# Sliding-window scores transposed on TensorE and exponentiated out of PSUM in a two-layer gated attention kernel

**Profiler page.** One profiled execution on the slowest core, in us unless ns is written; L12 is line 12 of the kernel. 1 busy time (PEld: TensorE's weight loads), 2 busy tenths in 40 slices (PEclk: granted clock), 3 DMA queues, 4 the chain that ended last, 5 costly groups with the idle time before them and its releaser, 6 DMA issues.

```text
span 373.7 us, 12654 instructions
## 1 busy us (share of the span) xinstructions
PE 290.3 (78%) x4683; PEld 247.0 (66%) x4683; DVE 250.9 (67%) x730; ACT 204.1 (55%) x446; POOL 259.1 (69%) x403
## 2 busy tenths in 40 slices
PE   1778496899999999960599799687977978877570
PEld 0655375899999999960245688566766856665560
DVE  6885633333333333412988968999999999999951
ACT  2513536254444545431238867778876987887400
POOL 4277778666656566676679366799988988899720
PEclk9999989699999999995579969989897998999695
DMA  8999772269999999517100125600000000000000
GB/s 263 371 356 361 182 276 80 58 195 273 288 315 326 314 339 325 151 26 195 39 0 0 9 22 41 47 4 20 11 11 11 11 10 11 11 11 11 11 11 21
DMA packets 82331, 46.86 MB, mean 125 GB/s; under 512 B 38638, under 2 KB 80149, under 8 KB 82017
## 3 DMA queue, kind: packets, MB, share of 16 engines
q1 hardware_dynamic: 78912, 41.75, 40.0%
q0 software_dynamic: 3072, 4.25, 3.6%
q10 hardware_dynamic: 288, 0.10, 0.1%
HBM read 36.01 MB, written 10.58 MB: 125 GB/s over the span
## 4 chain that ended last, share of the span: by engine, by line
PE 30%; POOL 23%; DVE 15%; issue 15%; DMA 10%; SPq 2%; ACT 1%; POOLq 1%; DVEq 0%; ACTq 0%
PE psum L1225 28%; POOL rope L554 10%; DVE arena L1142 7%; POOL xs_rows L437 6%; DMA xs_rows<-arena 4%; DVE arena L1150 3%; POOL yt_rows L464 3%; DMA arena<-xs_rows 2%; DMA yt_rows<-arena 2%; POOL arena L554 2%; PE psum L1343 2%; DMA arena<-yt_rows 1%; POOL arena L568 1%; POOL arena L571 1%; SPq L403 1%
## 5 line engine op out<-in xcount | busy, mean ns | idle before, releaser
L1225 PE MATMUL psum<-arena 128*32 128x36 f32 (+9 forms) x3978 | 219.3, 250 | 22.6 <-DVE arena L1150 11.0
L1225 PEld LDWEIGHTS psum<-arena 128*32 128x32 f32 (+3 forms) x3978 | 195.9, 149 | 40.8 <-issue 17.5
L554 POOL TENSOR_TENSOR rope<-rope,arena 128x64 f32<-128x64 f32 x156 | 82.0, 556 | 13.1 <-DVE arena L1142 11.7
L464 POOL DMA_INDIRECT yt_rows<-arena x64 | 60.3, 942 | 37.0 <-issue 20.1
L948 DVE TENSOR_TENSOR arena<-arena,psum 128x224 f32<-128x224 f32 x64 | 24.9, 389 | 59.7 <-ACT arena L679 54.9
L1142 DVE TENSOR_REDUCE arena<-rope 128x4 f32<-128x64 f32 x156 | 47.4, 357 | 3.4 <-ACT rope L782 3.4
L679 ACT ACTIVATE arena<-psum 128x224 f32<-128x224 f32 x64 | 22.9, 357 | 48.2 <-PE psum L1225 45.3
L782 ACT ACTIVATE rope<-psum 128x512 f32<-128x512 f32 (+4 forms) x52 | 36.4, 701 | 20.7 <-DVE arena L1150 12.6
L437 POOL DMA_INDIRECT xs_rows<-arena x32 | 32.5, 1015 | 17.0 <-issue 9.1
L1150 DVE STREAM_TRANSPOSE arena<-rope 128x512 f32<-128x512 f32 (+4 forms) x52 | 43.2, 831 | 0.0
L788 ACT ACTIVATE rope<-rope 128x512 f32<-128x512 f32 (+4 forms) x52 | 38.0, 731 | 5.3 <-POOL rope L554 4.8
(11 more groups left out here) (164 smaller groups left out, 379.1 us busy)
## 6 DMA issues: line engine op xcount, KB each, us to landing
arena<-in_L_ffn_w_dram SPq DMA_DIRECT2D x64, 256.0 KB, 4.5
arena<-in_L_ffn_wo_dram SPq DMA_DIRECT2D x32, 256.0 KB, 5.4
xs_rows<-arena SPq DMA_DIRECT2D x1, 3640.0 KB, 14.5
arena<-xs_rows SPq DMA_DIRECT2D x16, 227.5 KB, 4.8
rope<-in_c_rope_dram SPq DMA_DIRECT2D x1, 2048.0 KB, 9.2
arena<-yt_rows SPq DMA_DIRECT2D x8, 256.0 KB, 4.5
x<-in_L_attn_x_dram SPq DMA_DIRECT2D x4, 256.0 KB, 4.3
yt_rows<-arena POOLq DMA_INDIRECT x64
```

What stands on the lines that cost most here:

```text
L464: pool.indirect_dma_start(yt[:, :], bass.IndirectOffsetOnAxis(ap=xg.bitcast(I32)[0:CAP, b, u % QB, D:D + 1], axis=0), ysb[0:CAP, u, :], No ...
L554: pool.tensor_tensor(sl[:, :, lo:hi], sl[:, :, lo:hi], mx[:, s % SR, b, :].unsqueeze(2).to_broadcast([P, HG, hi - lo]), ALU.subtract).then ...
L1225: return pe.matmul(out, lhsT, rhs, start=start, stop=stop, skip_group_check=True)
```

**Timings so far.**

| quantity | value |
|---|---|
| time, median of 3 | 377.1 us (375.43 to 377.38) |
| time of the profiled execution | 375.57 us, span 373.7 us |
| mean granted clock of TensorE | 0.903 |
| busy PE, PE weight loads | 290.3 us, 247.0 us |
| busy DVE, ACT, POOL | 250.9 us, 204.1 us, 259.1 us |
| chain that ended last | PE 30%, POOL 23%, DVE 15%, issue 15%, DMA 10% |

**Task.**

```python
q, k, v = rope(x @ Wq), rope(x @ Wk), x @ Wv           # 2048 tokens, 16 heads of 8
ck, cv = blocks of 16 tokens of (k + pe, v + pe), weighted by wk_comp, wv_comp   # 128 blocks
a_comp = masked_softmax(q4 @ ck4.T * SCALE, (n + 1) * 16 <= token)      # compressed branch
top_idx = top_k(mean of the compressed scores, 2)
a_sel  = masked_softmax(q4 @ ks4.T * SCALE, token >= pos)    # 2 * 8 selected keys
a_win  = masked_softmax(q4 @ k4.T * SCALE, token - 32 < key <= token)   # sliding branch
g = softmax(x @ Wg + bg)
out = (g0 * a_comp @ cv4 + g1 * a_sel @ vs4 + g2 * a_win @ v4) @ Wo + bo
```

**Modification.** The window's scores leave the common path. They now come first in each head group of the score buffer. POOL subtracts their maximum into a buffer of its own (ws, three slots), PE transposes that in two 128x128 halves into PSUM bank 7, and ACT exponentiates the result out of PSUM into pw, which the value products read as weights. The columns of the window's output are ordered by partition group, so the layout of vw and vn2 changes too. DVE's 32x32 transpose and ACT's exponential hold only the selected and compressed branches. Copies, maxima, subtractions and exponentials use the exact compressed width 2s + 1 in place of the padded one, and POOL zeroes the padding of the five slots once. The masks are one row of 80 columns per step and one edge column. The keys have two masked copies in place of four, and one DVE product per tile spreads the queries in place of four ACT copies. The compressed values move to bank 6 and to steps 4 to 8.

```diff
-EXP_LAG, PT_LAG = 2, 3
+EXP_LAG, PT_LAG, TURN_LAG = 2, 3, 2
 VW_HALF = NSUB // 4
-CV_STEPS = (2, 3, 4, 5, 6)
+CV_STEPS = (4, 5, 6, 7, 8)
...
+WS = 3
...
-MV = 32 + WIN
-ARENA = 38900
+MV = WIN + SELN
+SCW = KCW + WIN
...
+
+
+def branches_at(s):
+
+    w = WIN + SELN
+    return (WIN, w), (w, w + 2 * s + 1), (0, WIN)
...
-        vw = carve([P, NSUB + 1, HG, 4, VR])
+        vw = carve([P, NSUB + 1, 4, HG, VR])
         assert used[0] <= spent_end, (used[0], spent_end)
         used[0] = spent_end
-        pt = carve([P, TR, HG * (NKB + 2), 32])
+        pt = carve([P, TR, HG, NKB, 32])
+        pw = carve([P, TR, 2, P])
+        ws = carve([P, WS, 2, HG, 32])
...
-        kw = carve([P, HG, 32 + S])
+        kw = carve([P, 2, 32 + S])
         kc = carve([P, KCW])
-        kc4 = carve([P, HG, KCW])
+        kc2 = carve([P, 2, KCW])
         cv = carve([P, NKB, HG, 2, 4, VR])
 
-        scw = HG * (KCW + WIN)
+        scw = HG * SCW
         in_rope = 2 * S // scw
...
-        selm = carve([P, NSUB, SELN], BF16)
+        steps_mask = mask[:, 0:NSUB * MV].rearrange("p (s c) -> p s c", c=MV)
+        edge = mask[:, NSUB * MV:NSUB * MV + 1]
...
-            sp.dma_start(mask.rearrange("p a b -> p (a b)"), c_mask.bitcast(BF16)).then_inc(mask_in, 16)
+            sp.dma_start(mask[:, :], c_mask.bitcast(BF16)).then_inc(mask_in, 16)
...
-            pool.memset(kc4[:, :, SELN + NBLK:], 0.0).then_inc(pads_set, 1)
...
+            pool.wait_ge(rope_rd, 4 * NG)
+            for r in range(SR):
+                pool.memset(sc[r][:, :, MV + 2 * r + 1:], 0.0).then_inc(pads_set, 1)
+
             def subtract(s):
 
-                w = comp_width(s // SPT)
                 pool.wait_ge(mx_set, 3 * (s + 1))
-                sl = sc[s % SR][:, 0:HG * (w + WIN)].rearrange("p (h c) -> p h c", h=HG)
-                for b, (lo, hi) in enumerate(((0, SELN), (SELN, w), (w, w + WIN))):
+                sl = sc[s % SR]
+                if s >= WS:
+                    pool.wait_ge(tw_mm, s - WS + 1)
+                pool.tensor_tensor(ws[:, s % WS, :, :, :].rearrange("p v h c -> p h v c"),
+                                   sl[:, :, 0:WIN].rearrange("p h (v c) -> p h v c", v=2),
+                                   mx[:, s % SR, 2, :].unsqueeze(2).unsqueeze(3).to_broadcast([P, HG, 2, 32]),
+                                   ALU.subtract).then_inc(sub_set, 1)
+                for b in range(2):
+                    lo, hi = branches_at(s)[b]
                     pool.tensor_tensor(sl[:, :, lo:hi], sl[:, :, lo:hi],
                                        mx[:, s % SR, b, :].unsqueeze(2).to_broadcast([P, HG, hi - lo]),
                                        ALU.subtract).then_inc(sub_set, 1)
...
-                for h in range(HG):
+                for h in range(2):
                     act.activation(kw[:, h, 32 + g * GW:32 + (g + 1) * GW], k2[:, g * GW:(g + 1) * GW], ACT.Copy,
                                    scale=hm[:, h:h + 1]).then_inc(kw_set, 1)
...
-            for h in range(HG):
-                act.activation(kc4[:, h, SELN:SELN + NBLK], kc[:, SELN:SELN + NBLK], ACT.Copy, scale=hm[:, h:h + 1]).then_inc(kc4_set, 1)
-            def spread_q(i, a):
-
-                if i >= 2:
-                    act.wait_ge(sc_mm, SPT * (i - 1))
-                act.activation(q4[:, i % 2, :, a, :], q2[:, i * P:(i + 1) * P].rearrange("p (s q) -> p s q", s=SPT),
+            for h in range(2):
+                act.activation(kc2[:, h, SELN:SELN + NBLK], kc[:, SELN:SELN + NBLK], ACT.Copy, scale=hm[:, h:h + 1]).then_inc(kc2_set, 1)
+            def spread_first(a):
+
+                act.activation(q4[:, 0, :, a, :], q2[:, 0:P].rearrange("p (s q) -> p s q", s=SPT),
                                ACT.Copy, scale=q4m[:, a:a + 1]).then_inc(q4_set, 1)
 
...
             for a in range(4):
-                spread_q(0, a)
+                spread_first(a)
...
             def take_scores(s):
 
-                w = comp_width(s // SPT) + WIN
+                w = MV + 2 * s + 1
                 act.wait_ge(sc_mm, s + 1)
                 if s >= SR:
                     act.wait_ge(pt_set, s - SR + 1)
-                act.activation(sc[s % SR][:, 0:HG * w].rearrange("p (h c) -> p h c", h=HG),
-                               scores_at(s)[:, :, 0:w], ACT.Copy).then_inc(sc_cp, 1)
+                act.activation(sc[s % SR][:, :, 0:w], scores_at(s)[:, :, 0:w], ACT.Copy).then_inc(sc_cp, 1)
 
             def exponentials(s):
-                w = comp_width(s // SPT) + WIN
+                w = MV + 2 * s + 1
                 act.wait_ge(sub_set, 3 * (s + 1))
-                act.activation(sc[s % SR][:, 0:HG * w], sc[s % SR][:, 0:HG * w], ACT.Exp, scale=SCALE).then_inc(p_set, 1)
+                act.activation(sc[s % SR][:, :, WIN:w], sc[s % SR][:, :, WIN:w], ACT.Exp, scale=SCALE).then_inc(p_set, 1)
+
+            def window_exponentials(s):
+                act.wait_ge(tw_mm, s + 1)
+                if s >= TR:
+                    act.wait_ge(pv_mm, s // SPT - 1)
+                act.activation(pw[:, s % TR, :, :].rearrange("p v c -> p (v c)"), psum[:, 7, 0:2 * P], ACT.Exp,
+                               scale=SCALE).then_inc(pw_set, 1)
 
...
-                if s // SPT + 1 < NT:
-                    for a in ((0,), (1,), (2, 3), ())[s % SPT]:
-                        spread_q(s // SPT + 1, a)
                 if 0 <= s - EXP_LAG < NSUB:
                     exponentials(s - EXP_LAG)
+                    window_exponentials(s - EXP_LAG)
...
-            dve.wait_ge(kw_set, NG * HG)
+            dve.wait_ge(kw_set, NG * 2)
             for i, blk in enumerate(blocks):
-                dve.tensor_copy(kc4[:, :, 8 * i:8 * i + 8], kw[:, :, bass.ds(blk * CB + 32, 8)]).then_inc(selk_set, 1)
+                dve.tensor_copy(kc2[:, :, 8 * i:8 * i + 8], kw[:, :, bass.ds(blk * CB + 32, 8)]).then_inc(selk_set, 1)
...
-                pc = psum[:, 7, (kb % 4) * D:(kb % 4 + 1) * D].rearrange("p (h c d) -> p h c d", c=4, d=HD)
+                pc = psum[:, 6, (kb % 4) * D:(kb % 4 + 1) * D].rearrange("p (h c d) -> p h c d", c=4, d=HD)
...
             def maxima(s):
 
-                w = comp_width(s // SPT)
-                sl = sc[s % SR][:, 0:HG * (w + WIN)].rearrange("p (h c) -> p h c", h=HG)
+                sl = sc[s % SR]
                 dve.wait_ge(sc_cp, s + 1)
                 if s >= SR:
                     dve.wait_ge(sub_set, 3 * (s - SR + 1))
-                for b, (lo, hi) in enumerate(((0, SELN), (SELN, w), (w, w + WIN))):
+                for b, (lo, hi) in enumerate(branches_at(s)):
                     dve.tensor_reduce(mx[:, s % SR, b, :], sl[:, :, lo:hi], AX, ALU.max).then_inc(mx_set, 1)
 
             def turn_probs(s):
 
-                nb = HG * (comp_width(s // SPT) // 32 + 2)
+                nb = comp_width(s // SPT) // 32
                 dve.wait_ge(p_set, s + 1)
+                dve.wait_ge(pads_set, 2 + min(s + 1, SR))
                 if s >= TR:
                     dve.wait_ge(pv_mm, s // SPT - 1)
-                dve.transpose(pt[:, s % TR, 0:nb, :],
-                              sc[s % SR][:, 0:nb * 32].rearrange("p (a b) -> p a b", b=32)).then_inc(pt_set, 1)
+                dve.transpose(pt[:, s % TR, :, 0:nb, :],
+                              sc[s % SR][:, :, WIN:WIN + nb * 32].rearrange("p h (a b) -> p h a b", b=32)).then_inc(pt_set, 1)
+
+            def spread_q(i):
+
+                if i >= 2:
+                    dve.wait_ge(sc_mm, SPT * (i - 1))
+                dve.tensor_tensor(q4[:, i % 2, :, :, :],
+                                  q2[:, i * P:(i + 1) * P].rearrange("p (s q) -> p s q", s=SPT).unsqueeze(2).to_broadcast([P, SPT, 4, SUB]),
+                                  q4m.unsqueeze(1).unsqueeze(3).to_broadcast([P, SPT, 4, SUB]), ALU.mult).then_inc(q4_set, 1)
 
...
+                if s % SPT == 1 and s // SPT + 1 < NT:
+                    spread_q(s // SPT + 1)
...
-                dst = psum[:, 7, (kb % 4) * D:(kb % 4 + 1) * D]
-                if kb >= 1:
+                dst = psum[:, 6, (kb % 4) * D:(kb % 4 + 1) * D]
+                if kb == 0:
+                    pe.wait_ge(v2_cp, 2 * NG)
+                else:
                     pe.wait_ge(cv_set, kb + 1)
                 pe.wait_ge(wvr_set, 1)
                 pe.wait_ge(wvd_set, 1)
                 ins = mm(dst, wvr[:, kb, :, :].rearrange("p a b -> p (a b)"), pew[:, 0:D], stop=False)
                 for t in range(4 * kb - 2, 4 * kb + 2):
                     if 0 <= t < NT:
-                        ins = mm(dst, wvd[:, (t + 2) % 4, :], vn2[:, t, :], start=False)
+                        ins = mm(dst, wvd[:, (t + 2) % 4, :], vn2[:, :, t, :], start=False)
                 if kb == 0:
...
             def scores(s):
 
-                w = comp_width(s // SPT)
-                pe.wait_ge(q4_set, 4 * (s // SPT + 1))
+                w = SELN + 2 * s + 1
+                pe.wait_ge(q4_set, 4 + s // SPT)
                 if s == 1:
```

(95 more changed lines are left out.)

**Estimate beforehand.** DVE was taken as the loop's bound: 17 us from shorter transposes and 4 from exact widths, less 10 for spreading queries, net about 11 us; some 6 reach the end, 377.1 - 6 = 371 us, range 364 to 380.

**After the run.** The kernel now needs 2.3% more time.

The changed kernel takes 385.84 us, median of 5 (383.81 to 399.07), against 376.72 us, median of 5 (375.43 to 377.38) for the kernel before. The ratio is 1.0226 with a 95% interval of 1.0181 to 1.0272: it is slower by 2.3%, where 371 us were forecast. The profiled execution of the changed kernel was a long one, 399.07 us, with TensorE's clock low for longer than in the others, so its start of the loop overstates the loss at the median.

What follows compares the result with a forecast made beforehand.

Steps and rivals of the forecast that it cites:

- the start of the loop: First steps, PE's own with 14.08 us of chain: the transposes cost about 2 us there, partly given back.
- the halved key copies: First steps of the loop: ACT's halved key copies partly give back the transposes' 2 us; no size of their own.
- DVE's saving: Attention loop, DVE: 0.26 us less per transpose, 17 us, plus 4 us from exact widths; net about 11 us.
- The queries' product: DVE, one 128x512 product per tile spreading the queries: 0.65 to 0.75 us, 15 times, so 10 us come back.
- 0.17 was summed: DVE's net saving per step of the attention loop, about 11 us over 64 steps.
- PE had room: Attention loop, PE: about 2.0 us of work per step, 2.35 us with the transposes, barely fits in 2.6 us.
- 0.43 us per pair of transposes: PE, every loop step: two 128x128 transposes add 0.43 us, 27 us in all, less some 0.1 us for narrower products.
- the 6 us that were forecast for the whole: Whole kernel: of DVE's net 11 us some 6 reach the end, 377.1 to 371 us.
- The forecast's other side: Loop: transposes and weight loads cost PE 0.7 us per step, PE becomes the bound, near 382 us; slower had 0.21.

**Why the prediction was wrong.**

**The step that failed: the start of the loop.** The prediction took the change for 2 us of transposes there, partly given back by the halved key copies. Its sum has no term for the stretch ahead of the loop, where the change puts five memsets that zero the padding. Those are the main cause of the loss: they delay the first scores, and TensorE's clock then stays at half for longer. They run on POOL just as DVE does the small serial work that selects the key blocks; a two-element cast took 1.96 us in place of 0.16 and ended with the last memset. From the start of this cast to the first score copy 5.7 to 6.2 us passed in the five profiled executions with memsets ahead of the loop, and 3.8 to 4.3 us in the three without. Both directions were run. The kernel before with five such memsets added and nothing else took 385.84 us against 377.77 (ratio 1.0226, 1.0162 to 1.029), the same ratio as the whole change (1.0226, 1.0181 to 1.0272). The changed kernel with its memsets moved into the first five steps took 377.02 us, ratio 0.9995 (0.9958 to 1.0033) to the kernel before.

**How 2 us became 8.** The stall leaves PE idle ahead of the first scores: in the 8 us before the first score copy it was idle for 3.4 us in the kernel before with memsets, 3.5 us in the changed kernel, and for 2.3 and 1.8 us in the kernel before and in the changed kernel with memsets moved. In all of them TensorE's clock fell to half around the first scores, but it stayed there 27 and 55 us in the first two and 6.8 us in the other two. At half clock PE sets the pace: with the memsets added to the kernel before, the first 22 steps took 48.0 us in place of 40.8 (7.2 of the 8.8 us between the spans of the two traces), and the changed kernel's profiled execution took 62.8 us where the one with moved memsets took 43.6. The changed kernel's profiled executions were long ones (399.07 and 401.35 us, 54.6 us of low clock); no trace shows one near its median, so the low stretch there is an estimate. The two executions at its median of 383.8 us had mean clocks of 0.916 and 0.909 over spans of 381.7 us, which is 64 and 69 us at half clock; 0.924 over 373.7 us, with the memsets moved, is 57 us. So the clock was low for 7 to 13 us more. The long execution lost 0.40 us per us of low clock (19.2 us over 47.8). If all of the extra lies at the start, this is an estimated 3 to 5 us, and with the 1.8 us of the stall 5 to 7 of the measured 6.8.

**DVE's saving was there.** Forecast was 0.26 us less per 32x32 transpose, and 0.26 us it was (964 to 698 ns where 768 elements per partition became 512). The queries' product was put at 0.65 to 0.75 us and took 0.78. From the score copy of step 22 to that of step 63 the changed kernel needed 87.0 us against 91.8: 4.9 us won over 41 steps, 0.12 us a step where 0.17 was summed. In the kernel with the moved memsets DVE was busy for 59.05 of the 60 us from 280 to 340 us, so it set the pace there, as forecast.

**PE had room late, not early.** Forecast was 0.43 us per pair of transposes. At full clock a pair held the chain for 0.22 us in the steps with the compressed values and for 0.37 us after them, at half clock for 0.43 and 0.62 us. Late, from 280 to 340 us, PE is busy for 55 of 60 us in the changed kernel and DVE still leads. Early, PE leads even at full clock in the changed kernel with moved memsets:

```profile
240.59 0.39 ACT arena L813
240.98 0.14 issue
241.12 0.41 PE psum L1533 x2
241.53 1.13 PE psum L1261 x36
242.65 0.37 PE psum L1533 x2
243.02 1.13 PE psum L1261 x36
244.15 0.37 PE psum L1533 x2
```

These lines of its chain that ended last are from steps 12 to 14: 1.50 us each, of which 0.37 are the new transposes, on a chain that holds little but PE. The kernel before made such steps in 1.3 us. In the steps with the compressed values it made one in 2.19 us at full clock, where this one took 2.45, of which 0.22 are transposes.

**Where the gain of the rest went.** The changed kernel with moved memsets ends with the same span as the kernel before, 373.7 us. It began its scores 1.3 us later, took 43.6 us in place of 40.8 to step 22, won 4.9 us to step 63, and took 26.8 us in place of 26.0 from there to the end: +1.3 + 2.8 - 4.9 + 0.8 = 0 us. The 1.3 us are older than the cast, which itself began 1.8 us later (212.60 against 210.85 us); the start of the cast lay anywhere from 209.6 to 215.0 us in the eight traces, and what moves it was not looked into. So of the 6 us that were forecast for the whole 4.9 are there late in the loop, and the start of the loop takes 2.8 of them back. That the transposes are the reason for those 2.8 us is what the chain suggests; it is not shown by a run, since leaving them out in the first 16 steps brought the low clock back for 51 us and took 388.91 us. Nor does any run set apart the compressed values, which the change moves two steps later, or the wider masks.

**The forecast's other side** was PE at 0.7 us per pair, bound throughout, and 382 us. Its time came near by luck, for its mechanism did not show: late in the loop the changed kernel is the faster one, and PE is not the bound there. The range ended at 380 us, because nothing in the sum had the clock as a term.

**What stays open** is what lets the clock rise again, and so why a longer stall keeps it low. The order of the traces, one to a kernel but for the changed one, is this: with memsets ahead of the loop PE was idle for 3.4 to 3.6 us in the 8 us before the first score copy, and the clock stayed low for 27 to 55 us, five times of five; without them it was idle for 1.8 to 2.3 us, and the clock stayed low for 6.8 us twice and for 51 us once. That third one had moved memsets and no transposes in the first 16 steps. PE was idle for 1.5 us in the 4 us behind its first score copy, against 1.1 us with the transposes in place, which took 6.8 us of low clock. So the idle time ahead of the first scores does not decide it alone.

The Trainium skill, "SBUF — State Buffer", section "Who interferes with whom", says that GpSimd and VectorE share a pair of ports, that a VectorE instruction in a mode that uses both pairs and a GpSimd instruction block each other, whichever comes first holding the pair for the whole instruction, and that copies and casts are among those that can enter such a mode. The traces agree that a cast can be shut out: in the changed kernel and in the kernel before with memsets it ended 0.02 us after the last memset, while MAX8 and FIND_INDEX8, under the same memsets, took their usual 0.28 us. But the cast waited for more than the memset under way when it came (0.56 us): it waited for all that followed, 1.8 us in all.

The Trainium skill, "TensorE: Matmul & The Clock Gate", section "What's actually happening", says that activity releases the throttle. Here it did not for a long time: in the changed kernel PE was busy for 16.00 of the 16 us from 225 to 241 us, all at a granted clock of 0.50, and the clock stayed at half until 273 us. The measurement decides.

**What to carry to other kernels.**

Small set-up work on an engine with nothing to do is not free: ask what its neighbour does in the same microseconds, above all when that is a serial chain of tiny instructions, and put the set-up where the neighbour has slack. Price a delay ahead of a stretch full of TensorE work by the clock in which that stretch may then run, and when a 2 us stall costs 8 us, look at the granted clock first. A change that takes work from the engine that sets the pace late can hand it to the one that sets the pace early, so sum each stage by itself.

**What the runs showed of the hardware that was not expected.**

- A two-element cast on DVE waited for five memsets on POOL: 1.96 us in place of 0.16 in the changed kernel, and 1.77 us in the kernel before with memsets, where it did not get in between two memsets of 0.52 us each.
- The low level of TensorE's clock (0.50 granted) lasted 6.8, 27.3, 41.0, 51.2 or 54.6 us from the same place of near-identical programs, in part with PE busy throughout.
- Taking 16 pairs of PE transposes out of the start made the kernel no faster, and in the kernel with moved memsets slower by 12 us (388.91 against 377.02, on two chips; 1.0254 and 0.9995 times the kernel before on the same chip).
